# Order of VectorE's rotation, statistics and logits, and the slot of the output transpositions, in a fused attention and mixture-of-experts layer

### Which function is being tuned?

```python
x = x + layernorm(attention(layernorm(x), Wq, Wk, Wv, Wo, bo))   # x: 32 sequences x 256 tokens x 128
x = x + layernorm(moe(layernorm(x), router_w, router_b, w1, b1, w2, b2, ow1, ob1, ow2, ob2))

# attention: 16 heads of 8, rotary embedding on q and k
scores = einsum('bhqd,bhkd->bhqk', q, k) * sm_scale
mask = (j > i) | (j < i - 127)                                   # causal, window of 128
out = einsum('bhqk,bhkd->bhqd', softmax(where(mask, -inf, scores)), v) @ Wo.T + bo
# moe: top-1 of 8 experts with 160 places each; tokens without a place take the overflow network
```

### What was edited?

On VectorE `rotary(n + 3)` moves from behind maximum 4 to behind maximum 3; the last part of the layer norm statistics and `logits_out(n - 4)` move from behind maximum 3 to behind maximum 4. On TensorE `o_T(n - 1)` moves from the slot with u = 5 to that with u = 4.

```diff
@@ vector engine, step(n, par, has)
                 if place:
                     route_slot(0, 1)
-                for part in parts[2:]:
-                    norm_stats_of(n, st, part)
-                if has(n - 4):
-                    logits_out(n - 4)
+                if has(n + 3):
+                    rotary(n + 3)
                 if has(n + 1):
                     row_max(n + 1, 4)
                 if mark:
                     route_mark(0, 1)
                 if place:
                     route_slot(0, 2)
-                if has(n + 3):
-                    rotary(n + 3)
+                for part in parts[2:]:
+                    norm_stats_of(n, st, part)
+                if has(n - 4):
+                    logits_out(n - 4)
                 if has(n + 1):
                     row_max(n + 1, 5)
@@ tensor engine, step(n, par, has)
-                    if has(n - 1) and u == 5:
+                    if has(n - 1) and u == 4:
                         o_T(n - 1)
```

### What does the profiler show before the change?

One profiled execution on the slowest core, in us unless ns is written; L12 is line 12 of the kernel. 1 busy time (PEld: TensorE's weight loads), 2 busy tenths in 40 slices (PEclk: granted clock), 3 DMA queues, 4 the chain that ended last, 5 costly groups with the idle time before them and its releaser, 6 DMA issues.

```text
span 769.2 us, 20357 instructions
## 1 busy us (share of the span) xinstructions
PE 669.3 (87%) x5144; PEld 461.9 (60%) x5206; DVE 575.1 (75%) x2375; ACT 508.7 (66%) x1202; POOL 465.6 (61%) x772
## 2 busy tenths in 40 slices
PE   1579999999999999999899999999986689899992
PEld 0345666655556665655566666656553378799881
DVE  4368888878888888788888888888994464766642
ACT  2447778777777777778777787887766525455652
POOL 4327666666667666666676666767656577754023
PEclk9589999999999999999999999999999789999997
DMA  8322222222222222222222222222220399212120
GB/s 235 97 55 58 66 69 63 65 62 66 56 56 61 65 63 63 66 61 63 56 55 68 60 65 65 68 60 58 70 56 15 87 122 236 57 42 75 43 83 21
DMA packets 68014, 54.83 MB, mean 71 GB/s; under 512 B 12256, under 2 KB 63200, under 8 KB 67936
## 3 DMA queue, kind: packets, MB, share of 16 engines
q1 hardware_dynamic: 63328, 48.88, 26.8%
q10 hardware_dynamic: 1872, 3.80, 1.8%
q0 software_dynamic: 2736, 1.35, 0.9%
HBM read 11.37 MB, written 9.08 MB: 27 GB/s over the span
## 4 chain that ended last, share of the span: by engine, by line
PE 48%; DVE 17%; issue 14%; ACT 5%; SPq 5%; DMA 4%; POOL 4%; DVEq 1%; POOLq 0%; ACTq 0%
PE ps_a L1389 7%; PE ps_o L1417 7%; PE ps_s L1404 7%; DVE ps_a L473 5%; PE ps_w L1336 4%; PE ps_s L1499 4%; PE ps_w L1329 3%; DVE ln_st L511 3%; PE ps_o L1422 3%; DVE neg_max L473 2%; DMA x_sb<-in_x 2%; ACT probs L1121 2%; PE ps_b L1432 2%; SPq L412 2%; SPq L413 2%
## 5 line engine op out<-in xcount | busy, mean ns | idle before, releaser
L1121 ACT ACTIVATE probs<-ps_s 128x512 f32<-128x512 f32 x384 | 230.2, 610 | 67.0 <-PE ps_s L1404 66.9
L473 DVE CUSTOM_DVE_ANT_0 ps_a<-ps_a,mask_sb 128x256 f32<-128x256 f32 x512 | 207.5, 447 | 71.3 <-PE ps_a L1389 59.8
L1389 PE MATMUL ps_a<-k_diag,qT 128*128 128x512 f32 x384 | 183.5, 479 | 21.0 <-DVE neg_max L473 20.7
L945 POOL TENSOR_SCALAR_AFFINE_SELECT probs<-probs 128x512 f32<-128x512 f32 x256 | 157.6, 640 | 71.5 <-ACT probs L1121 71.5
L1404 PE MATMUL ps_s<-q_diag,kT 128*128 128x512 f32 x384 | 186.2, 486 | 4.3 <-DMA q_diag<-negT 1.8
L955 POOL TENSOR_SCALAR_AFFINE_SELECT probs<-probs 128x512 f32<-128x512 f32 x128 | 81.7, 638 | 63.0 <-ACT probs L1121 59.8
L1389 PEld LDWEIGHTS ps_a<-k_diag,qT 128*128 128x128 f32 x384 | 75.4, 196 | 38.5 <-DVE neg_max L473 33.6
L1404 PEld LDWEIGHTS ps_s<-q_diag,kT 128*128 128x128 f32 x384 | 72.1, 188 | 36.2 <-issue 16.1
L465 DVE TENSOR_REDUCE neg_max<-ps_a 128x4 f32<-128x512 f32 x128 | 87.5, 684 | 5.5 <-PE ps_a L1389 4.7
L1417 PE MATMUL ps_o<-probs,v_aug 128*32 128x256 f32 x1024 | 81.8, 391 | 0.1
L960 POOL DMA_INDIRECT slot_tok<-tok_id,slot_i x64 | 63.9, 998 | 19.2 <-issue 18.9
(11 more groups left out here) (169 smaller groups left out, 1220.8 us busy)
## 6 DMA issues: line engine op xcount, KB each, us to landing
k_diag<-kT SPq DMA_DIRECT2D x256, 64.0 KB, 2.0
q_diag<-qT SPq DMA_DIRECT2D x192, 64.0 KB
x_dram<-x_sb SPq DMA_DIRECT2D x1, 4096.0 KB
out_x<-fin SPq DMA_DIRECT2D x16, 256.0 KB, 2.3
q_diag<-qT SPq DMA_DIRECT2D x64, 48.0 KB
w_sb<-in_w SPq DMA_DIRECT2D x8, 256.0 KB, 5.5
q_diag<-negT SPq DMA_DIRECT2D x64, 16.0 KB
slot_tok<-tok_id,slot_i POOLq DMA_INDIRECT x64
```

The source lines that it names most:

```text
L473: last = v.tensor_tensor_reduce(i, i, mask_sb[:, 1, 0:T], -1.0, -NEG, ALU.add, ALU.min, neg_max[:, 1, h:h + 1])
L945: last = gp.affine_select(out=d, in_=d, compare_op=ALU.is_ge, fill=zero, base=1 - a, pattern=[[0, HG], [3 - 2 * a, P]], channel_multiplier ...
L1121: s.activation(o, i, ACT.Exp, scale=SM_SCALE).then_inc(exp_done, 1)
L1389: mm(bank, q, keys, start=k > 0, stop=True).then_inc(sa_done, 1)
```

### How fast was the old version?

| what | value |
|---|---|
| time, median of 3 runs | 769.36 us |
| the profiled execution's own time | 770.97 us |
| its span | 769.2 us |
| PE busy | 669.3 us (87%) |
| PEld busy | 461.9 us (60%) |
| DVE busy | 575.1 us (75%) |
| ACT busy | 508.7 us (66%) |
| POOL busy | 465.6 us (61%) |
| mean granted TensorE clock | 0.965 |

### What happened to the run time?

New time over old: 0.9847, so faster.

The kernel with the change takes 759.2 us (median of 6 runs, 757.36 to 761.36), beside 770.12 us for the kernel before in the same comparison (768.62 to 772.89). The ratio is 0.9847, with a 95% interval of 0.9818 to 0.9875: 1.5% faster. The profiled execution took 760.11 us; its span is 758.4 us and its mean granted TensorE clock 0.962, against 0.965 before. From 150 to 500 us both traces show a granted clock of 1.00 (2.4 GHz), so in that stretch, which holds most of the attention phase, the clock is not where the time went.

The account below looks back on a forecast made before the run. TensorE and VectorE were taken to bound the kernel by handing work back and forth; 0.14 us for each of about 31 sequences is 4.4 us, so 769.4 - 4.4 = 765.0 us, between 759.5 and 770.3.

Parts of the forecast that it names:

- TensorE waits for maximum 5 around the change: TensorE: maximum score product 7 starts once VectorE has read maximum 5; output transpositions behind it hold 0.44 us of the chain.
- VectorE does the same work between maximum 3 and maximum 5: VectorE: the change adds no work, only the order inside moves, so maximum 5 still ends near 314.1.
- The transpositions take 0.44 us from behind the wait: TensorE: 0.44 us leaves from behind product 7, which starts at about 314.27 instead of 314.11; net 0.28 us per sequence.
- The release of product 6 by VectorE: VectorE: with the rotation starting at 310.74, product 6 is released at 312.92, 0.92 us being needed for maximum and release.
- 0.51 + 0.44 + 0.4 = 1.35 us: TensorE, product 6's release to product 7: product 6 0.51 us, output transpositions 0.44 us, score product 5 some 0.4 us.
- Only half of it reaches the end: Sequence's end: VectorE's last maximum binds after less than 0.28 us, leaving 0.14 us a sequence, 4.4 us in all.
- A way to a slower kernel: Fifth slot: transpositions wait for later logits, delaying score product 5 and its exponential; 0.1 us a sequence, 772.5 us; slower 0.19.

### Why the direction was right and the size was wrong

The main cause of the 11 us is one move on TensorE: in each of the 32 sequences four output transpositions, which held everything behind them by 0.36 us, left the stretch that begins when VectorE has finished maximum 5 (which releases maximum score product 7, L1389) and went ahead of that wait, where TensorE had idle time. With that move alone the kernel took 756.64 us, ratio 0.9846, the same as the whole change (0.9847). The new order on VectorE alone gave 767.11 us beside 767.1 us, ratio 0.999 (0.9964 to 1.0017), nothing that can be told from no effect.

Point by point:

- *TensorE waits for maximum 5 around the change, and the transpositions behind that wait are on the path.* Right. An extra set of them ahead of the wait cost nothing that could be measured (ratio 0.9995), and the same set behind it cost 1.9%.
- *VectorE does the same work between maximum 3 and maximum 5, so maximum 5 ends where it did.* Right: GpSimd takes over the negated maxima twice a sequence (L923), behind maximum 5 and behind maximum 11. From the second to the next first, a stretch that holds VectorE's reordered work, it is 9.04 us before and after the change, and 9.02 to 9.04 us in most steps with VectorE's new order alone.
- *The transpositions take 0.44 us from behind the wait, but product 7 starts 0.16 us late, net 0.28 us.* Near, and partly by luck, as two errors cancel in part. The 0.44 us was the piece that the chain of waits showed; the distance from the first output transposition to the first key transposition, 0.36 us before (314.45 to 314.81), was the term to take. And product 7 is hardly late: it starts 0.07 us after the end of maximum 5 (308.92 to 308.99), 0.05 us before. The release of product 6 by VectorE was forecast well (1.19 us ahead of product 7's old start; it starts at 307.79, 1.20 us ahead of product 7). The work from there to product 7 was taken as 0.51 + 0.44 + 0.4 = 1.35 us, the last term without a row. The trace after has 0.50, 0.38 and 0.32 us from start to start, 1.20 us in all. The marks give a gain of 0.32 us in nearly every sequence.
- *Only half of it reaches the end, 0.14 us a sequence, since VectorE's last maximum is out just 0.28 us ahead of the end of GpSimd's selection and would bind next.* This is the step that failed, and it made the forecast 765.0 us; without it the same sum gives 769.4 - 31 times 0.28 = 760.7 us. The gap of 0.28 us between two engines was read as the slack of a second, independent chain. It wasn't one: VectorE's late maxima follow TensorE too, and 0.32 us a sequence reached the end.

The lines that suggest the last point were in the trace before. Between maximum 9 and maximum 10 VectorE waits for the layer norm's root from ScalarE (L534 on L1160), and that root stands in ScalarE's order behind exponentials, of which the one at 316.68 waits for a score product on TensorE. Before:

```profile
316.68 0.60 ACT L1121 ACTIVATE probs<-ps_s 128x512 f32<-128x512 f32 x1 [0.71 <-PE ps_s L1404]
...
318.81 0.17 DVE L534 SCALAR_TENSOR_TENSOR ln_t<-ln_h 128x6 f32<-128x6 f32 x1 [0.23 <-ACT ln_h L1160]
...
321.67 0.64 POOL L955 TENSOR_SCALAR_AFFINE_SELECT probs<-probs 128x512 f32<-128x512 f32 x1 [1.02 <-ACT probs L1121]
...
321.83 0.14 DVE L473 DVE_READ_ACCUMULATOR2_ANT neg_max<- 128x1 f32 x1
```

and after:

```profile
311.11 0.60 ACT L1121 ACTIVATE probs<-ps_s 128x512 f32<-128x512 f32 x1 [0.71 <-PE ps_s L1404]
...
313.24 0.17 DVE L534 SCALAR_TENSOR_TENSOR ln_t<-ln_h 128x6 f32<-128x6 f32 x1 [0.21 <-ACT ln_h L1160]
...
316.21 0.63 POOL L955 TENSOR_SCALAR_AFFINE_SELECT probs<-probs 128x512 f32<-128x512 f32 x1 [1.15 <-ACT probs L1121]
...
316.25 0.14 DVE L473 DVE_READ_ACCUMULATOR2_ANT neg_max<- 128x1 f32 x1
```

Measured from the hand-over behind maximum 5 (314.31 and 309.17), the norm's first step comes 0.43 us sooner (4.50 to 4.07), the selection 0.32 us sooner (7.36 to 7.04), and VectorE's last maximum 0.44 us sooner (7.66 to 7.22, the end of the last line). The gap to VectorE didn't shrink. In this step it grew from 0.34 us (321.97 to 322.31, the selection's end) to 0.45 us (316.39 to 316.84), in most steps from 0.28 to 0.40 us. With the move on TensorE alone and VectorE's order untouched, its last maximum was out 7.21 us after that hand-over (7.65 us before; medians over the steps from 150 to 500 us). With a second set of transpositions behind the wait it was 8.08 us, 0.43 us later, and the gap stayed at 0.28 us in most steps. So VectorE's end moved with TensorE in both directions. The chain of waits after agrees: from 307.79 to 317.24 it lies on TensorE without a break, and begins so:

```profile
307.79 0.39 PE ps_a L1388
308.18 0.23 PE ps_a L1389
308.41 0.51 PE ps_b L1432 x4
```

So 31 times 0.32 to 0.36 us, 10 to 11 us, was there to be forecast, and the sum should have gone by the interval that one moved item holds, with no discount for an engine whose own waits end at TensorE.

A way to a slower kernel had been named: the transpositions wait for the later logits, score product 5 behind them is late, and so is its exponential, at a cost in the end. Of this only the lateness came. The transpositions waited for logits 0.4 us over the whole span, and ScalarE's wait for score products grew by 19 us (67.0 to 86.2 us), but none of it reached the end. The growth needs VectorE's new order: with the move on TensorE alone ScalarE's wait stayed at 67.0 us.

The Trainium skill, "TensorE: Matmul & The Clock Gate", section "Architectural detail: the array is 16× 32×32, not 1× 128×128", says that TensorE may pull weight loads ahead of running matmuls, while VectorE and ScalarE take their instructions strictly in order; the section "Step-by-step: what each phase is for" adds that the matmuls keep program order. By that rule the transpositions could not slip into the wait by themselves. The traces agree: written behind product 7, the transpositions started 0.34 us after it (314.11 and 314.45 before), though their input and their bank were ready earlier, as an extra set of the same transpositions could run ahead of product 7.

### What carries over to other kernels?

Where an in-order engine waits for another, look for work written behind that wait whose inputs are ready before it: moved ahead, it cost nothing here, as the idle time there was not full, and its interval to the next work came off the path (0.36 us moved, 0.32 us gained). Before discounting such a gain for a second engine that seems nearly critical, follow that engine's own waits back through the stretch; if they end at the engine that gets faster, it moves along. An extra copy of the moved work, once on either side of the wait, tests whether there is room ahead and measures the price behind.

### What was not expected of the hardware?

Where two equal sets of four 128x128 transpositions stood directly behind product 7, the second held the next work by 0.36 us, but the first held the second by 0.43 us (319.42, 319.85, 320.21). A single set in the same place held the next work by 0.36 us. The cause of the 0.07 us was not tested.

With the transpositions moved, VectorE's two orders leave different room at the same time. With the old one TensorE still waits 15.4 us over the span for VectorE ahead of the L1389 products, with the new one 1.2 us, and more of its wait then lies ahead of the masked products (23.4 us, 8.6 us with the old one). Whether anything could use that room wasn't tried.
